# Last gated sums of a mixture-of-experts layer shared between VectorE, ScalarE and GpSimd

## The diff under test

VectorE sums the tiles 24 to 28 only. For tiles 29, 30 and 31 ScalarE multiplies both rows by their gates, in place, and GpSimd adds the two rows and then adds their sum to X. ScalarE's queue stores these three tiles. SyncE's last two stores hold tiles 24 and 25, and tiles 26 to 28. A semaphore tells ScalarE that the gates of the last group are there. The helper `gate` of ScalarE is renamed `gate_exps`.

```
--- before.py
+++ after.py
@@ -171,6 +171,7 @@
 GATES = {(1, 12): 5}
 SOON = 4
 CLOSED = 24
+POOLS = 29
 EARLY = 5
 YOURS = 8

@@ -599,6 +600,10 @@
         ys_full = sem("ys_full")
         half_in = sem("half_in")
         combined = sem("combined")
+        pool_half = sem("pool_half")
+        pool_combined = sem("pool_combined")
+        gated = sem("gated")
+        weighted = sem("weighted")
         out_done = sem("out_done")

         LOADS_W = 1 + E
@@ -728,12 +733,12 @@
             branch(sp, reload)
             experts(1)
             ov = out.rearrange("b (n p) d -> p (b n) d", p=P)
-            for tiles in PARTS[1]:
+            for tiles in PARTS[1][:2] + [range(24, 26), range(26, POOLS)]:

                 at = slice(tiles[0], tiles[-1] + 1)
                 sp.wait_ge(combined, TILES + at.stop)
                 sp.dma_start(ov[:, at, :], X[:, at, :]).then_inc(out_done, 16)
-            sp.wait_ge(out_done, 16 * len(PARTS[1]))
+            sp.wait_ge(out_done, 16 * 5)

 
         @block.gpsimd
@@ -831,6 +836,12 @@
             scatter(SECOND[2])
             for n in range(SOON, NST):
                 send(1, n)
+            end = Link(pool, pool_half)
+            for t in range(POOLS, TILES):
+                both_y = chosen[1][:, t, :, :]
+                pool.wait_ge(weighted, 2 * (t + 1 - POOLS))
+                end(pool.tensor_tensor(both_y[:, 0, :], both_y[:, 0, :], both_y[:, 1, :], ALU.add))
+                pool.tensor_tensor(X[:, t, :], both_y[:, 0, :], X[:, t, :], ALU.add).then_inc(pool_combined, 1)

 
         @block.vector
@@ -909,6 +920,8 @@
                 link(dve.reciprocal(den[:, 0:n], den[:, 0:n]))
                 link(dve.tensor_scalar(gate[0][:, G.cols], den[:, 0:n], 0.5, None, ALU.mult))
                 link(dve.tensor_tensor(gate[1][:, G.cols], gate[0][:, G.cols], e2[:, G.g, 0:n], ALU.mult))
+                if G is SECOND[-1]:
+                    dve.sem_inc(gated, 1)

             def sum_up(buf, src, n, link):

@@ -1299,13 +1312,13 @@
             dve.wait_ge(w_again, 16 * (1 + E))
             place_biases(1)
             experts(1)
-            for t in range(CLOSED, TILES):
+            for t in range(CLOSED, POOLS):
                 combine(1, t)

 
         @block.scalar
         def _(act):
-            def gate(G):
+            def gate_exps(G):
                 act.wait_ge(diff_ready, G.ph + 1)
                 act.activation(e2[:, G.g, 0:G.tiles], diff[:, G.g, 0:G.tiles], ACT.Exp).then_inc(gate_exp, 1)

@@ -1335,7 +1348,7 @@
                     act.activation(yt[:, N % 2, :], bank[6][:, 0:ST], ACT.Identity,
                                    bias=wbuf[:, N % 2, B2_AT:B2_AT + 1]).then_inc(yt_full, 1)
                     if (f, n) in GATES:
-                        gate(PHASES[GATES[f, n]])
+                        gate_exps(PHASES[GATES[f, n]])

             def attend(pl):

@@ -1386,13 +1399,23 @@
             act.wait_ge(w_loaded, 16 * LOADS_W)
             act.wait_ge(bias_in, 1)
             for G in FIRST:
-                gate(G)
+                gate_exps(G)
             experts(0)
             branch(act, attend)
             act.wait_ge(bias_in, 2)
             for G in SECOND[:2]:
-                gate(G)
+                gate_exps(G)
             experts(1)
+
+            ov = out.rearrange("b (n p) d -> p (b n) d", p=P)
+            act.wait_ge(gated, 1)
+            act.wait_ge(y_in[1][3], 16)
+            for t in range(POOLS, TILES):
+                for k in range(2):
+                    act.activation(chosen[1][:, t, k, :], chosen[1][:, t, k, :], ACT.Copy, scale=gate[k][:, t:t + 1])\
+                        .then_inc(weighted, 1)
+            act.wait_ge(pool_combined, TILES - POOLS)
+            act.dma_start(ov[:, POOLS:, :], X[:, POOLS:, :]).then_inc(out_done, 16)

 
         @block.tensor
```

## The computation

```
x = x + 0.5 * ffn(layernorm(x))     # mixture of experts, pass f = 0
x = x + attention(layernorm(x))
x = x + 0.5 * ffn(layernorm(x))     # the same weights, pass f = 1

# ffn: scores = x @ Wr + br; the best 2 of 8 experts, softmax of their scores as weights
for i in range(8):
    h = relu(x_i @ W1[i] + b1[i])
    out = out + (h @ W2[i] + b2[i]) * weights[..., i]
```

## The kernel as it stood

| | us |
|---|---|
| median of 3 runs | 937.86 |
| the profiled execution's own time | 934.6 |
| its span in the trace | 932.8 |
| PE busy in the span | 797.6 |
| ACT busy | 748.7 |
| DVE busy | 460.4 |
| POOL busy | 339.2 |

### One profiled run, no edit

How to read it: one execution, slowest core, us unless ns; L and a number is a source line. 1 busy time by engine, 2 the same in 40 slices (tenths; PEclk the granted TensorE clock), 3 DMA queues, 4 the chain that set the end, 5 groups by cost and what they waited for, 6 DMA issues and landing times.

```text
span 932.8 us, 16514 instructions
## 1 busy us (share of the span) xinstructions
PE 797.6 (86%) x5445; PEld 422.7 (45%) x5445; DVE 460.4 (49%) x1739; ACT 748.7 (80%) x1019; POOL 339.2 (36%) x405
## 2 busy tenths in 40 slices
PE   3629999988688988889889888999889879999992
PEld 3527888866521222222222222222212268888881
DVE  7576322465557385323655545434443457422463
ACT  1417888845489989999999999999999947888881
POOL 3677777535601120000210002100570424775552
PEclk9999999999889999999999999999999979999996
DMA  8423433312101000000000000005111012432424
GB/s 248 116 81 87 129 90 84 114 36 68 31 19 46 2 1 1 2 1 1 2 1 2 1 1 2 1 5 177 39 53 26 30 41 59 128 92 81 149 81 136
DMA packets 65098, 52.78 MB, mean 57 GB/s; under 512 B 7846, under 2 KB 58839, under 8 KB 65008
## 3 DMA queue, kind: packets, MB, share of 16 engines
q1 hardware_dynamic: 55920, 34.73, 13.5%
q0 software_dynamic: 9088, 16.94, 5.6%
HBM read 29.56 MB, written 23.90 MB: 57 GB/s over the span
## 4 chain that ended last, share of the span: by engine, by line
PE 52%; ACT 21%; DVE 13%; issue 10%; POOL 1%; DMA 1%; ACTq 0%; SPq 0%; POOLq 0%; DVEq 0%
ACT arena L1357 21%; PE psum L1429 13%; PE psum L1442 12%; PE psum L1532 10%; PE psum L1518 4%; PE psum L1461 3%; PE psum L1494 2%; PE psum L1408 2%; PE psum L1417 2%; PE psum L1472 1%; PE psum L1489 1%; DVE oT L1051 1%; DVE X L1004 1%; POOL chosen_y L777 1%; PE psum L1467 1%
## 5 line engine op out<-in xcount | busy, mean ns | idle before, releaser
L1357 ACT ACTIVATE arena<-psum 128x1024 f32<-128x1024 f32 x512 | 474.4, 1126 | 23.9 <-PE psum L1518 23.6
L1532 PE MATMUL psum<-arena,V 128*16 128x512 f32 x2048 | 270.5, 600 | 14.4 <-DVE oT L1051 13.8
L769 POOL DMA_INDIRECT sorted_x<-XN,dest x128 | 124.4, 972 | 147.0 <-DVE dest L932 109.2
L1330 ACT ACTIVATE arena<-psum,arena 128x256 f32<-128x256 f32 x312 | 138.4, 474 | 32.2 <-PE psum L1429 32.0
L1429 PE MATMUL psum<-arena 128*128 128x256 f32 x624 | 153.1, 390 | 1.6 <-ACT arena L1322 0.9
L1442 PE MATMUL psum<-arena 128*128 128x256 f32 x624 | 150.4, 384 | 0.0
L1518 PE MATMUL psum<-weights 32*128 32x512 f16 x1024 | 101.9, 388 | 43.9 <-ACT arena L1357 38.9
L777 POOL DMA_INDIRECT chosen_y<-own,y_at x108 | 105.8, 980 | 81.2 <-DVE own L1028 56.0
L1429 PEld LDWEIGHTS psum<-arena 128*128 128x128 f32 x624 | 115.7, 196 | 16.5 <-DVE arena L1021 2.3
L1442 PEld LDWEIGHTS psum<-arena 128*128 128x128 f32 x624 | 115.0, 194 | 13.9
L786 POOL TENSOR_TENSOR sq<-qk 128x256 f32<-128x256 f32 x32 | 19.8, 618 | 221.1 <-DVE V L1105 221.1
(11 more groups left out here) (174 smaller groups left out, 761.8 us busy)
## 6 DMA issues: line engine op xcount, KB each, us to landing
xs<-sorted_x SPq DMA_DIRECT2D x78, 130.0 KB, 2.2
weights<-chosen_y SPq DMA_DIRECT2D x5, 1024.0 KB, 5.3
weights<-in_L_ffn_W_dram SPq DMA_DIRECT2D x2, 2048.0 KB, 8.9
weights<-in_L_ffn_W_dram SPq DMA_DIRECT2D x16, 256.0 KB, 6.4
sorted_x<-zeros SPq DMA_DIRECT2D x23, 130.0 KB, 5.4
X<-in_L_attn_x_dram SPq DMA_DIRECT2D x8, 256.0 KB, 4.3
sorted_x<-XN,dest POOLq DMA_INDIRECT x128, 2.3
weights<-chosen_y SPq DMA_DIRECT2D x1, 2048.0 KB, 8.4
```

The costliest lines, as they stand in the source:

```text
L769: pool.indirect_dma_start(xs_dram, bass.IndirectOffsetOnAxis(ap=dest[:, k, i:i + 1], axis=0), XN[:, i, :], None).then_inc(scattered[G.g], 16)
L1330: act.activation(hid[:, N % 2, c, :], bank[c][:, 0:ST], ACT.Relu, bias=wbuf[:, N % 2, B1_AT + c:B1_AT + c + 1]).then_inc(relu_done, 1)
L1357: act.activation(probs[:, u % PSLOTS, :], psum[:, at:at + 2, :].rearrange("p b n -> p (b n)"), ACT.Exp, scale=UNSCALE).then_inc(exp_done, 1)
L1532: mm = pe.matmul(bank[6][32 * j:32 * j + VW, :], V[:, b % 2, c, 4 * g + j, :], probs[:, u % PSLOTS, j % 2 * 512:(j % 2 + 1) * 512], start= ...
```

## On the chip

Change in run time: +0.76%.

The changed kernel takes 944.64 us (median of 6 runs, 944.1 to 946.19) against 937.79 us (6 runs): ratio 1.0076, 95% interval 1.0058 to 1.0093. It is slower by 6.85 us. The profiled execution took 944.2 us, its span is 942.4 us.

The account below looks back on a forecast made before the run. The prediction took the end to be bound by the second fetch, ScalarE's gates, GpSimd's additions and the last store, with store traffic alongside: 930.3 + 0.1 + 2.4 = 932.8 against 932.4 us, likeliest +0.1, hence 938.0 us, range 937.0 to 939.3.

Parts of the forecast that it names:

- forecast of no change: Whole kernel: 938.0 us against 937.86 us; chances: within 0.2% 0.86, slower 0.09, faster 0.05.
- VectorE finishes 2 us sooner, and its branch no longer sets the end: End of kernel: six of sixteen multiply-adds leave VectorE, which finishes at 927.4 us; the ScalarE and GpSimd branch ends last.
- The second fetch lands about 5.1 us after issue: Last fetch of rows: issued just ahead of the first store at 921.6 us, it lands near 926.3 us.
- Two gates in 0.96 us, six additions in 3.0 us, GpSimd done 0.9 us later than VectorE was before: Last three tiles: ScalarE's gates take 0.48 us each, GpSimd's six additions 0.5 us each with waits, ending at 930.3 us.
- The last store meets an almost empty queue and takes 2.2 to 2.5 us: Last store, now 192 KB: DMA queue nearly dry, so 2.2 to 2.5 us to landing instead of 2.9.
- The end follows the last store: End of span: 930.3 + 0.1 + 2.4 = 932.8 us against 932.4 before, +0.4 us at most, likeliest about +0.1.
- The risk named for a slower end: Last tiles: ScalarE and GpSimd operations half as long again and ScalarE's first store late, together 2.5 us, giving 940.4 us.

## Looking back

### Why the forecast of no change was wrong

**The main cause, shown.** At the close of the program GpSimd's DRAIN, an entry in its queue, ends 9.0 us behind the end of GpSimd's last instruction, and the closing barrier, where all engines wait for each other, waits for it. The change gave GpSimd additions behind its last scatter: its last instruction now ends 11.1 us behind the end of that scatter, and DRAIN and barrier follow 9.4 us later. Before the change the DRAIN ended 4.4 us ahead of the last store's landing; after it, 6.7 us behind. A 0.10 us MEMSET on GpSimd behind VectorE's last sum, put into the kernel before, made it slower by the same factor (1.0076). With the six additions moved from GpSimd to VectorE the changed kernel came back to 1.0003 (0.9989 to 1.0017), and with an explicit DRAIN between GpSimd's scatters and its additions to 1.0007 (0.9989 to 1.0025).

**VectorE finishes 2 us sooner, and its branch no longer sets the end: the second half right, the first nearly.** Counted from the end of the last scatter, VectorE's sums were to end at 8.4 us and ended at 930.77 - 921.98 = 8.8, where they had ended at 10.5: 1.7 us sooner. GpSimd was done later, at 11.1.

**The second fetch lands about 5.1 us after issue: right.** It took 5.07 us.

**Two gates in 0.96 us, six additions in 3.0 us, GpSimd done 0.9 us later than VectorE was before: nearly right.** From the start of the first gate to the first addition it was 0.78 us, and the six additions took 933.05 - 930.17 = 2.9 us. GpSimd was done 11.1 us behind the last scatter, 0.6 us later than VectorE was before; 11.3 us had been forecast.

**The last store meets an almost empty queue and takes 2.2 to 2.5 us: right.** 2.3 us. It landed 935.4 - 921.98 = 13.4 us behind the last scatter, and before the change 932.4 - 918.97 = 13.4 us. So for the last data in DRAM the change is worth nothing; the forecast had a landing later by 0.4 us at most.

**The end follows the last store: this is the step that failed.** The sum stopped at the landing of the last store and took for granted that what follows stays as it was, 0.4 us. It was 0.4 us before only because the slowest of the engines' closing DRAINs was over by then; in the changed kernel it was 7.0 us. The forecast counted each engine's work and put its closing at nothing, although the trace of the kernel before has the record: 11,018 ns in GpSimd's queue, with 4.4 us of slack. That record alone did not say that the 9.0 us would start again at a later instruction; the later runs showed that. With both the sum would have been: last addition at 930.3 us + 9.0 + 0.3 (from the end of the DRAIN to the end of the span, read from the changed kernel) = 939.6 us of span, 6.8 us more, 944.7 us in all; 944.64 was measured.

**The risk named for a slower end was the wrong one.** Slower operations and a late first store of ScalarE's queue were to cost 2.5 us. The operations took 0.39 us on ScalarE and 0.45 us on GpSimd, less than the 0.48 and 0.47 us that the forecast had, and with the last store put back on SyncE's queue the kernel took 946.12 us, so the queue is not the cause.

**A short DRAIN can't be taken for granted.** The closing DRAINs of these two kernels took 7 ns on SyncE, 142 to 504 ns on ScalarE, VectorE and TensorE, and 9.6 to 11.0 us on GpSimd. On the page "VectorE: DVE Perf Modes", section "The DRAIN you can't avoid", the Trainium skill says of the DRAINs that the runtime adds in its preamble and postamble that they take about 12 ns each, on all five engines. The DRAINs at the opening of the changed kernel agree for four engines, 7 to 10 ns, and not for GpSimd, 188 ns behind its first MEMSETs. The closing ones agree for SyncE alone. All of them are recorded at lines of the kernel, so they need not be the ones that the page means; what one costs is read from the trace.

**What stays open.** What GpSimd does in the 9 us isn't shown, nor is it fully shown that the scatters cause it. A DRAIN behind 25 ordinary instructions at the start of the kernel ended 0.1 us behind them, and a closing DRAIN with only the six additions since an explicit one did so too, while every DRAIN with scatters since the last one was slow; but no DRAIN was run behind hundreds of us of ordinary instructions without scatters. It does not look like waiting for the scattered data: before the change the last scatter's rows had landed at 920.1 us and the DRAIN ended at 928.0, and in the changed kernel they had landed at 923.2 us, yet the DRAIN ended 9.0 us behind an addition that ended at 933.05. On the page "Perfetto Trace Analysis", section "DMA Instruction — SWDGE (GPSIMD)", the Trainium skill says that the record of a scatter ends when its descriptors are written and not when the data has moved; the trace agrees, 0.97 us of record and 2.1 us from the last one's start to the landing, but that explains only the first 1.2 of the 9 us. The number of scatters matters little if at all between half and all of them. In a single run of the changed kernel with two more DRAINs, one ahead of all scatters and one behind the 142 of the first pass, the latter ended 8.4 us behind the last of them, and the closing one, with the 142 of the second pass since, 9.0 us behind the last addition. Whether a few scatters leave less wasn't tried, nor were DMAs of other kinds from GpSimd's queue.

### What to carry to other kernels

Work moved onto an idle engine at the end of a kernel also moves that engine's closing DRAIN, for which the closing barrier waits. Before giving GpSimd late work in a kernel where it scatters by indirect DMA, look up in the queue entries of the closing line how long its DRAIN is and how much slack it has: here 9.0 us behind its last instruction, with 4.4 us of slack. If the work must go there, an explicit DRAIN right behind the last scatter, where GpSimd waits anyway, hides most of the 9 us (the closing DRAIN was then 0.56 us, and the kernel took 939.21 us instead of 944.64). Where GpSimd does not wait anyway the DRAIN shows: one between the first pass and attention left GpSimd idle for 12.2 us instead of 2.0, and that kernel took 953.68 us in its single run. Otherwise let GpSimd's last scatter be its last instruction.

### What the hardware showed that was not expected

- A DRAIN on GpSimd was slow wherever indirect scatters stood between it and the DRAIN before, and nowhere else: it ended 8.4 to 9.1 us behind the last instruction then, and 0.1 us behind it with only 25 ordinary instructions or six additions there (records of 0.65 and 0.56 us).
- Idle time of GpSimd ahead of its last instruction took nothing off the delay: with 10.5 us of it between the last scatter and a tiny MEMSET, the DRAIN ended 9.1 us behind the MEMSET; right behind a scatter it ended 9.0 us later.
- The sum of two 128x128 tiles in SBUF took 0.45 us on GpSimd and 0.28 us on VectorE. Even with the DRAIN hidden the change gained nothing that could be measured: ratio to the kernel before 1.0003 (0.9989 to 1.0017) with these additions on VectorE, 1.0007 (0.9989 to 1.0025) with them on GpSimd behind an explicit DRAIN.
